# An expert layer behind a normalised bottleneck: the order of the first loads and of the first two samples' stages

### What does this kernel compute?

```
for each of 16 samples x (256 tokens x 256), with the profile id of the sample:
  z = relu(x @ down_w[id] + down_b[id])                 # 256 -> 128
  y = x + z @ up_w[id] + up_b[id]
  n = layernorm(y) * g[id] + b[id]
  h = n @ Wm + bm                                       # viewed as 8 heads of 32
  w = softmax(h_head @ expert_emb)                      # 16 experts for each token and head
  every expert e: eo[e] = gelu(h_head @ W1[e] + b1[e]) @ W2[e] + b2[e]
  out = x + concat_heads(sum over the two largest w of w[e] * eo[e]) @ Wo + bo
```

### What does the change do?

On the DMA queue W1 is loaded right behind sample 0's inputs, and the inputs of sample 4 (its profile somewhat later) and sample 0's second half of parts come ahead of the store of sample 0's route. ScalarE makes the high part of W1 ahead of sample 0's `scale_ynT`, VectorE the low part ahead of sample 0's heads. Of sample 1, only down and up stay ahead of the first block; its turn comes behind sample 0's `turn_route` in block 1, its heads and logits behind the experts of block 0 in the same block. Its rectify goes to VectorE, and its selection starts behind the first weighting. Down of sample 2 is in block 0, up in block 1, as before, but ahead of the experts. The other hunks give the waits and the ring of banks that this order needs.

```diff
-FIRST_PAIR = ((None, None), ("up", 2), ("turn", 2), ("heads0", 2), ("heads1", 2), ("logits", 2), ("up", 3), (None, None))
-FIRST_STEPS = {1: (5, 9), 2: (9, 13), 3: (13, 19), 4: (19, 19)}
+FIRST_PAIR = ((None, None), (None, None), ("turn", 2), ("heads0", 2), ("heads1", 2), ("logits", 2), ("up", 3), (None, None))
+FIRST_STEPS = {1: (0, 6), 2: (6, 12), 3: (12, 19), 4: (19, 19)}
...
-FIRST = ((2, "down", 0), (2, "up", 0), (3, "down", 1), (2, "turn", 0), (3, "up", 1), (2, "heads0", 0), (3, "heads1", 0),
-         (2, "logits", 0), (3, "turn", 1))
+FIRST = ((2, "down", 0), (2, "up", 0), (2, "turn", 0), (2, "heads0", 0), (3, "heads1", 0), (1, "down", 1), (2, "logits", 0),
+         (1, "up", 1))
...
-WARM = {("down", 0): 1, ("up", 0): 1, ("down", 1): 1, ("turn", 0): 0, ("up", 1): 1, ("heads0", 0): 0, ("heads1", 0): 1,
-        ("logits", 0): 0, ("turn", 1): 4}
+WARM = {("down", 0): 1, ("up", 0): 1, ("turn", 0): 1, ("heads0", 0): 0, ("heads1", 0): 0, ("down", 1): 0, ("logits", 0): 0, ("up", 1): 8}
...
@@ the DMA queue
             load_x(0)
+            for q in range(HPT):
+                sp.dma_start(w1_raw[HD * q:HD * (q + 1)], w1).then_inc(w1_loaded, 16)
             for dst, src in ((ident_s, ident), (bm_s, bm), (wm_s, wm)):
                 sp.dma_start(dst[:], src).then_inc(head_consts, 16)
             load_xT(1)
             load_profile(1)
             load_x(1)
             sp.dma_start(emb_s[:], emb).then_inc(emb_loaded, 16)
-            for q in range(HPT):
-                sp.dma_start(w1_raw[HD * q:HD * (q + 1)], w1).then_inc(w1_loaded, 16)
...
             load_sample(3)
+            load_xT(4)
+            load_x(4)
+            load_parts(0, 1)
             store_route(0)
             load_first_wb()
-            load_parts(0, 1)
             load_wb_split(0, 1)
             store_parts(1)
+            load_profile(4)
             load_parts(1, 0)
             store_route(1)
             load_wb_split(1, 0)
-            load_sample(4)
             store_parts(2)
@@ GpSimd
             add_up_bias(1)
+            low_parts(0)
+            add_up_bias(2)
             inverse_deviation(1)
-            low_parts(0)
+            inverse_deviation(2)
             low_parts(1)
-            add_up_bias(2)
...
-                    if k == 1:
-                        inverse_deviation(2)
@@ ScalarE
             rectify(0)
-            rectify(1)
+            high_w1()
             scale_ynT(0)
-            high_w1()
-            first_high_parts()
-            scale_ynT(1)
+            high_part_0(0)
+            act.wait_ge(first_hi_ready, 1)
+            place(act, 0, 0, 1, hi[0][:, 0])
             half_angle(0)
+            act.wait_ge(lo_ready, 1)
+            place(act, 0, 1, 1, lo[0][:, 0])
+            high_part_0(1)
...
-                        if j == 3 and k == 0:
+                        if j == 1 and k == 0:
+                            rectify(2)
+                        if j == 3 and k == 1:
+                            scale_ynT(1)
                             keep_heads_1()
                             high_parts(1)
                             keep_logits_1()
-                            rectify(2)
-                        if j == 1 and k == 1:
+                        if j == 1 and k == 2:
                             half_angle(1)
@@ VectorE
             normalise(0)
+            low_w1(0)
+            low_w1(1)
+            keep_heads(0, 0)
+            keep_heads(0, 1)
+            rectify_1()
+            logit_differences(0)
+            choose(0, 0, 4)
             residual(1)
+            choose(0, 4, CHOOSE)
             statistics(1)
+            keep_route(0)
             aggregate(1)
-            keep_heads(0, 0)
-            low_w1(0)
-            keep_heads(0, 1)
             normalise(1)
-            low_w1(1)
-            logit_differences(0)
-            choose(0, 0, CHOOSE)
-            keep_route(0)
-            logit_differences(1)
-            choose(1, 0, 5)
+            residual(2)
+            statistics(2)
+            aggregate(2)
+            normalise(2)
...
                     if k == 1:
                         weight(0, 0)
                         weight(0, 1)
-                        normalise(2)
+                        logit_differences(1)
                     if 0 < k < 5:
                         choose(1, *FIRST_STEPS[g])
@@ TensorE
                     for j in range(GE):
                         hidden(GE * k + j)
+                if k == 0:
+                    down(2)
+                if k == 1:
+                    turn_route(0)
+                    up(2)
+                    turn(1)
                 if k > 0:
                     experts(k - 1, 0)
                     experts(k - 1, 1)
+                if k == 1:
+                    heads(1, 0)
+                    heads(1, 1)
+                    logits(1)
                 for key in small_stages(k):
                     run(*key)
-                    if key == ("heads1", 1):
-                        turn_route(0)
```

More of the change, by code:

```diff
@@ L69, in small_stages @@
 def small_stages(k):
-    if k == 0:
-        return [("heads0", 1), ("heads1", 1), ("logits", 1), ("down", 2)]
+    if k < 2:
+        return []
     name, s = stage(k // BLOCKS, k % BLOCKS)
@@ L111, in ring_order @@
             large(("last", 0))
+        if k == 1:
+            large(("route", 0))
+            small(next(uses) % 4, ("up", 2))
+            small(next(uses) % 4, ("turn", 1))
         if k > 0:
             large(("out", k - 1))
+        if k == 1:
+            for i, name in enumerate(("heads0", "heads1", "logits")):
+                small(i, (name, 1))
+        if k == 0:
+            small(0, ("down", 2))
         for key in small_stages(k):
             small(next(uses) % 4, key)
-            if key == ("heads1", 1):
-                where[("route", 0)], before[("route", 0)] = where[key], []
-                holder[where[key]].append(("route", 0))
         if turned_in(k) is not None:
@@ L494, in rectify @@
                 act.wait_ge(small_filled[b], filled[("down", s)])
+                if s == 2:
+                    act.wait_ge(small_filled[where[("up", 1)]], filled[("up", 1)])
                 nc.scalar.activation(zT[:], single[b][:, 0:TOK], ACT.Relu, bias=pf[s % TRING][:, DB:DB + 1]).then_inc(small_drained[b], 1)
@@ L513, in high_parts, with high_part_0 @@
                                      ACT.Identity).then_inc(hi_ready, 1)
[L515 to L524, removed]
+            def high_part_0(c):
+                b = where[(f"heads{c}", 0)]
+                act.wait_ge(small_drained[b], drained[(f"heads{c}", 0)])
+                nc.scalar.activation(hi[0][:, c], hT[0][:, c], ACT.Identity).then_inc(first_hi_ready, 1)
             def keep_heads_1():
@@ L586, in residual @@
                 dve.wait_ge(xb_ready, 2 * s + 2)
+                if 0 < s < 3:
+                    dve.wait_ge(yn_ready, 2 * s)
                 nc.vector.tensor_tensor(y[:].rearrange("p t d -> p (t d)"), single[b],
@@ L602, in normalise @@
                 dve.wait_ge(rstd_step, 2 * s + 2)
+                if 0 < s < 3:
+                    dve.wait_ge(small_filled[where[("turn", s - 1)]], filled[("turn", s - 1)])
                 for t in range(T2):
@@ L605, in normalise, with rectify_1 @@
                                             ALU.subtract, ALU.mult).then_inc(yn_ready, 1)
+            def rectify_1():
+                b = where[("down", 1)]
+                dve.wait_ge(small_filled[b], filled[("down", 1)])
+                dve.wait_ge(small_filled[where[("up", 0)]], filled[("up", 0)])
+                nc.vector.tensor_scalar(zT[:], single[b][:, 0:TOK], pf[1][:, DB:DB + 1], 0.0, ALU.add, ALU.max).then_inc(small_drained[b], 1)
             def scale_ynT(s):
```

### What did one profiled run look like?

How to read it: one execution, slowest core, us unless ns; L and a number is a source line. 1 busy time by engine, 2 the same in 40 slices (tenths; PEclk the granted TensorE clock), 3 DMA queues, 4 the chain that set the end, 5 groups by cost and what they waited for, 6 DMA issues and landing times.

```text
span 653.2 us, 15009 instructions
## 1 busy us (share of the span) xinstructions
PE 632.1 (97%) x5770; PEld 403.8 (62%) x5770; DVE 534.4 (82%) x1070; ACT 555.5 (85%) x570; POOL 400.5 (61%) x389
## 2 busy tenths in 40 slices
PE   7679999899999999999999999999999999999998
PEld 5456565566666666666666666666666666665565
DVE  2878897798989888898988989898888989978444
ACT  1567987799888888988888988889898898999994
POOL 2137665575666667666666766666675766566573
PEclk9899999999999999999999999999999999999999
DMA  7676896979869595985949689595967759394940
GB/s 204 204 174 159 211 219 137 228 192 219 201 147 232 133 224 149 212 209 136 226 140 224 164 197 215 131 221 149 220 178 173 164 136 220 92 224 108 225 84 33
DMA packets 40465, 116.22 MB, mean 178 GB/s; under 512 B 6090, under 2 KB 27210, under 8 KB 36170
## 3 DMA queue, kind: packets, MB, share of 16 engines
q1 hardware_dynamic: 40010, 115.00, 74.3%
q10 hardware_dynamic: 384, 0.26, 0.2%
HBM read 100.30 MB, written 14.42 MB: 176 GB/s over the span
## 4 chain that ended last, share of the span: by engine, by line
PE 86%; DMA 4%; DVE 4%; SPq 4%; ACT 2%; issue 1%; DVEq 0%; ACTq 0%
PE psum L940 35%; PE psum L949 34%; PE psum L900 5%; PE psum L868 4%; PE psum L882 2%; PE psum L846 2%; PE psum L837 2%; DMA wb<-route_scratch 2%; ACT hid L550 2%; SPq L294 1%; PE psum L859 1%; DMA hid<-in_w 1%; DMA route_scratch<-routeT 1%; SPq L291 1%; DVE wout L740 1%; PE psum L905 1%
## 5 line engine op out<-in xcount | busy, mean ns | idle before, releaser
L550 ACT ACTIVATE hid<-psum,b_s 128x1024 f32<-128x1024 f32 x512 | 531.2, 1121 | 63.3 <-PE psum L940 63.3
L450 POOL TENSOR_TENSOR total<-total,wout 128x512 f32<-128x512 f32 x190 | 247.5, 1303 | 148.3 <-DVE wout L740 134.7
L940 PE MATMUL psum<-parts,w_s 128*128 128x512 f32 x1024 | 285.8, 418 | 8.0 <-DVE wout L740 7.5
L740 DVE SCALAR_TENSOR_TENSOR wout<-psum,b_s,wb 128x256 f32<-128x256 f32 x512 | 220.7, 478 | 75.5 <-PE psum L949 69.8
L949 PE MATMUL psum<-hid,w_s 128*32 128x256 f32 x4096 | 247.6, 382 | 0.1
L940 PEld LDWEIGHTS psum<-parts,w_s 128*128 128x128 f32 x1024 | 183.9, 188 | 64.3 <-ACT hid L550 17.1
L949 PEld LDWEIGHTS psum<-hid,w_s 128*32 128x32 f32 x4096 | 120.0, 109 | 113.0 <-ACT hid L550 45.1
L445 POOL TENSOR_TENSOR total<-wout 128x512 f32<-128x512 f32 x32 | 41.3, 1292 | 46.8 <-DVE wout L740 46.7
L432 POOL TENSOR_TENSOR lo<-hT,hi 128x256 fp32r<-128x256 f32 x32 | 23.6, 756 | 29.4 <-ACT hi L512 25.7
L868 PE MATMUL psum<-ynT,wm_s 128*128 128x256 f32 x128 | 35.7, 404 | 0.0
L900 PE MATMUL psum<-wo_s,mixT 128*128 128x256 f32 x120 | 33.9, 405 | 0.0
(11 more groups left out here) (64 smaller groups left out, 411.8 us busy)
## 6 DMA issues: line engine op xcount, KB each, us to landing
wb<-route_scratch SPq DMA_DIRECT2D x116, 512.0 KB, 8.7
parts<-parts_scratch SPq DMA_DIRECT2D x62, 256.0 KB, 6.3
xT<-in_xt SPq DMA_DIRECT2D x16, 256.0 KB, 12.6
pf<-in_prof SPq DMA_DIRECT2D x16, 256.0 KB, 11.3
xin<-in_x SPq DMA_DIRECT2D x16, 256.0 KB, 12.3
parts_scratch<-hi SPq DMA_DIRECT2D x31, 128.0 KB
parts_scratch<-lo SPq DMA_DIRECT2D x31, 128.0 KB
out_rows<-fin SPq DMA_DIRECT2D x15, 256.0 KB, 5.8
```

Of the source, the lines that this page charges most:

```text
L450: nc.gpsimd.tensor_tensor(total[:], total[:], wout[:, g, h * HALF:(h + 1) * HALF], ALU.add).then_inc(summed, 1)
L550: nc.scalar.activation(hid[k % 2][:, j], hidden_banks(n), ACT.Gelu, bias=b1_s[:, e:e + 1]).then_inc(gelu_done, 1)
L740: last = nc.vector.scalar_tensor_tensor(out=wout[:, g, at:at + TOK], in0=expert_bank(k, h)[:, j * TOK:(j + 1) * TOK], scalar=b2_s[:, e:e + 1],
L940: last = nc.tensor.matmul(hidden_banks(n)[:, cols], w1_s[:, e], parts[c][:, cols], start=True, stop=True)
```

### What were the times without the change?

| | before |
|---|---|
| median of the runs | 658.72 us |
| the profiled execution's own time | 654.99 us |
| its span | 653.2 us |
| mean granted TensorE clock | 0.997 |
| TensorE busy | 632.1 us (97%) |
| ScalarE busy | 555.5 us (85%) |
| VectorE busy | 534.4 us (82%) |
| GpSimd busy | 400.5 us (61%) |

### Did it help?

Change in run time: -0.48%.

The changed kernel takes 655.20 us (median of 21 runs, 653.09 to 656.43); the kernel before, measured beside it, 658.09 us (21 runs, 655.64 to 661.73). The ratio is 0.9952, with a 95% interval of 0.9938 to 0.9965: 2.9 us or so less, under 1%. The profiled execution took 653.09 us, its span is 651.3 us, and its mean granted clock 0.997. The scatter, too, fell: from 6.1 us between the extremes to 3.3 us.

The account below looks back on a forecast made before the run. The bound was a chain: expert matmuls' start, sample 0's wb, VectorE's selection for sample 1. 1.5 us from the start plus 2.2 of 6.37 idle TensorE us make 3.7 off 658.7: 655.0 us, range 649.5 to 660.5.

Parts of the forecast that it names:

- W1 (the experts' first weight matrix) is loaded ahead of other inputs: At the kernel's start: W1 ahead of about 1 MB of loads brings the first gate matmul forward, winning 1.5 us.
- Sample 0's selection starts 3 us earlier: In the opening: wb is asked for 2.5 to 3 us earlier, moving the first weighting from 41.62 to about 38.5 us.
- Sample 1's selection is ready near 55 us: On VectorE: ready near TensorE's arrival at the route near 55.5 us, before 59.12; 2.2 of 6.37 idle us won.
- The other side that the prediction named: VectorE's queue, with sample 2's normalisation, delays first weighting and selection; sample 1's route comes 4 us late: 662.7 us; no separate chance.
- Everything behind runs at TensorE's pace: Behind the opening: TensorE sets and keeps the pace; sample 4's earlier loads change nothing there.

### Why the forecast time held and its reason did not

The forecast was 655.0 us and 655.2 us were measured, but that the two are so close is luck. The forecast took 3.7 us off a kernel before at 658.72 us (3 runs); measured were 2.9 us off 658.09 (21 runs), and they were won in another place. The prediction held that the gain comes from the opening (the work ahead of about 60 us) and that nothing changes behind. Step by step:

- *W1 (the experts' first weight matrix) is loaded ahead of other inputs, which brings the first of its matmuls 1.5 us forward.* It did, between the first traces: 24.81 us instead of 26.32; it passes 1.25 MB of loads, rather than the 1 MB counted. But the gain did not travel: the first weighting (VectorE's first product with the routing weights wb) began at 41.61 us, against 41.62, as VectorE waited 3.51 us for wb.
- *Sample 0's selection starts 3 us earlier, so its wb is asked for 2.5 to 3 us earlier and the first weighting moves to about 38.5 us.* This step failed, in two places. The selection did start 3.1 us earlier (20.77 against 23.90), but sample 1's residual now lies inside it and the turning of the route on TensorE waits behind other matmuls, so the route's store was issued only 1.4 us earlier (32.49 against 33.90). And it now stood behind 1 MB of new loads (sample 4's two and the two of parts, 256 KB each) and landed in 4.2 us instead of 2.6. Without the new loads in front of it, and the rest of the opening as in the change, it landed in 1.7 us and the first weighting began at 39.87 us. With the store put in front and the loads behind it, the weighting began at 40.33 us and the whole took 654.35 us, no measurable difference: the loads then came late.
- *Sample 1's selection is ready near 55 us, 16.5 us behind the first weighting, and TensorE turns its route at 55.5.* It was ready at 60.86 us and turned at 60.91 (59.12 before). Of the 5.9 us missed, 3.1 came with the late weighting and 2.8 from the stretch between the weighting and the finished selection, which took 19.3 us. The second term is the prediction's own: in the two kernels whose first weighting did come earlier this stretch took 19.7 and 19.9 us, and the route was turned at 60.06 and 59.83 us, still behind 59.12. The other side that the prediction named, a full VectorE queue in front of TensorE with the route 4 us late, is what happened, at about half of its price.
- *Everything behind runs at TensorE's pace, and the earlier loads of sample 4 change nothing.* This failed most, and the main cause of the gain lies in it. The kernel before did not run at TensorE's pace behind 60 us: VectorE waited 5.6 us for wb between 100 and 126 us, and TensorE stood still for 3.87 us with it. The prediction read a busy time of 10.00 us of 10 from 50 to 60 us as if it held for all that follows; from 80 to 120 us the same trace has 38.50 us of 40, and from 120 to 130 us 7.63 of 10.

The main cause of the measured outcome is the DMA queue's part of the change. The kernel before left the queue half idle while it waited for sample 0's route (a DMA share of 0.50 from 30 to 40 us, 0.69 in the changed kernel) and had too much on it from 70 us on; the loads of sample 4's x and of sample 0's second half of parts were moved into the idle stretch. In the whole change the waits for wb near 102 and 124 us went away; with these moves alone one of 1.7 us was left. With them alone, and no new order on any engine and W1 in its old place, the kernel took 654.74 us, 2.1 us less than the kernel before beside it (656.84), with a ratio of 0.9951 (0.9931 to 0.9971; it isn't the quotient of the two medians, which is 0.9968), against 0.9952 for the whole change. With the rest of the change alone (W1 early, the stages of sample 1 put behind sample 0's route) it took 655.49 us, 1.35 us less than the same 656.84, a ratio of 0.9980 (0.9958 to 1.0002), and VectorE waited for wb again, for 2.3 us. The traces rank the two parts in the same way: from the turning of sample 1's route to that of sample 3's the kernel before took 84.9 to 85.5 us in three traces, the queue's part alone 82.6, the rest alone 83.9 and the whole change 81.8 in two; and from there to the end every trace took 508.5 to 508.8 us.

In the opening the change gives and takes. With the new order the time between the routes of samples 1 and 2 is 0.7 us longer in every trace, and against the first traced execution of before the change is 1.8 us slower up to sample 1's route. But two further ones reached it 4.7 and 5.1 us later than that, and at least 1.4 us later than either of the changed kernel. In the first of the two, 1.6 us of this was lost by the first expert matmuls (27.91 us instead of 26.32) and the rest where TensorE's clock fell to 1.2 GHz around idle times of 2.6 and 2.4 us; the changed kernel, whose idle times there are at most 1.3 us, kept 2.4 GHz from 30 us on in both traces. Over 58 executions of before the mean granted clock had a median of 0.990, and the median time was 658.5 us in the 24 at 0.988 or less and 655.4 us in the 9 at 0.994 or more. Of the changed kernel 17 of 21 executions lie at 0.994 or more, and of the three others with the new opening 7 of 10, 11 of 12 and 8 of 12; of the three kernels that kept the old opening and moved loads only 1 of 10, 2 of 10 and none of 12 do. So with the new order on the engines the clock falls less, while the queue's part without it is about as fast.

The parts overlap: sample 4's move alone gave 0.9972, that of parts 0.9964, both together 0.9951, and both with the new opening 0.9952. For sample 4's loads the trace gives the reason, as the wait for wb near 102 us is gone and the other is down to 1.6 us. For parts alone it does not: its one trace still waits for wb for 5.0 us, so the cause of that gain is not shown. What stays open is how much of the 2.9 us the opening's part holds when it acts with the rest. By the ratios nothing is left for it beside the queue's part, by the medians 0.8 us (2.9 less 2.1, of two series of runs), and the intervals allow both. W1's early load was not tried without the new order of the stages, so the two are not told apart.

### What carries over to other kernels?

Look for idle stretches of the DMA queue, not of the compute engines only, and put loads there that are due later; but ask of each what small, urgent transfer then stands behind it. Ahead of saying that a stage "runs at an engine's pace", read that engine's busy time in each stretch up to where it really is full: a lead won ahead of the next wait for another queue can be lost in it, as the 1.5 us of W1's early load were in a wait of 3.51 us for wb. And judge a small gain by several traces, since one execution may hide the wait, or the fall of the clock, that the others pay for.

### What did the runs show of the hardware?

- A 128 KB store of a route landed in 1.7 us where it was put first, in 2.6 and 4.2 us behind other loads, and in 6.6 us in the stretch in which the queue was far behind (each from its issue to that of the load that waits for it). The two stores of the high parts took 1.23 us to issue in the changed kernel and 5.63 us in the kernel before, so that the issuing itself is late for what comes next.
- From 30 us on, TensorE's granted clock fell to the lower level behind idle times of 2.62, 2.43 and 1.80 us in one trace and of 2.62, 2.42 and 2.48 us in another of the same program, and not in the third, with idle times of 2.61, 2.41 and 2.37 us. At the lower level, 32 expert matmuls took 3.46 us instead of 1.93.
